# Gather stage of a two-layer graph network: additions between the maxima, one register load per group, the penalty mask on ScalarE

### Which function is being tuned?

```python
h = jnp.maximum(_layernorm(x), 0.0)
e = leaky_relu(concat([h[src], h[dst], emb_rel[edge_type]], 1) @ attn_fc_w.T @ attn_fc2_w.T)
m = segment_max(e, dst)
ex = jnp.exp(e - m[dst])
alpha = ex / segment_sum(ex, dst)[dst]
x = x + segment_sum(alpha * h[src], dst) + h @ loop_weight
```

### What does the change do?

The penalty mask is made from `mine` by ScalarE (`miss`) instead of from `wide` by VectorE. VectorE reads the 16 tile numbers of a group in one place instead of in three; the 16 additions of the group before are placed as 3, then one after each of the four maxima, then 5 before `weighs` and 4 behind it. TensorE's products follow that order, and the first four of a group now come at the end of its own step. ScalarE builds 5 matrices ahead of `miss` and `keep` and 11 behind them, and none between `shrinks` and `exps`.

```diff
-                wait(dve, spread, QUAD * (g - 1))
-                dve.tensor_scalar(other[:, s], wide[:, s], k.iota_p[:, 0:1], LOW, ALU.not_equal, ALU.mult).then_inc(others, 1)
...
+            def miss(g, r, i):                       # ScalarE
+                s = r % 2
+                act.wait_ge(minds, g + 1)
+                if isinstance(g, int) and g == 0:
+                    act.wait_ge(emptied, 1)
+                wait(act, spread, QUAD * (g - 1))
+                act.activation(other[:, s], mine[:, s], ACT.Identity, scale=-LOW, bias=low[:, 0:1]).then_inc(others, 1)
...
-            def adds(g, r, i, a, b):
+            def homes(g):
                 dve.wait_ge(shrunk, g + 1)
-                tiles = load_numbers(nc, mybir.EngineType.DVE, k.tile_row[0:1, bass.ds(g * S + a, b - a)], TILES - 1)
+                return load_numbers(nc, mybir.EngineType.DVE, k.tile_row[0:1, items(g)], TILES - 1)
...
                 masks(g, r, i)                       # VectorE
                 scores(g, r, i)
                 if then:
-                    adds(*before(g, r, i), 0, 2)
-                tops(g, r, i)
+                    tiles = homes(old)
+                    adds(old, o, tiles, 0, 3)
+                for q in range(QUAD):
+                    top_of(g, q)
+                    if then:
+                        adds(old, o, tiles, 3 + q, 4 + q)
+                runs(g, r, i)
                 if then:
-                    adds(*before(g, r, i), 2, 8)
+                    adds(old, o, tiles, 7, 12)
                 weighs(g, r, i)
                 if then:
-                    adds(*before(g, r, i), 8, S)
+                    adds(old, o, tiles, 12, S)
...
                 turn(g, r, i)                        # TensorE
+                for q, (a, b) in enumerate(((4, 5), (5, 7), (7, 8), (8, 9))):
+                    if then:
+                        sums(*before(g, r, i), a, b)
+                    values(g, r, i, q)
                 if then:
-                    sums(*before(g, r, i), 0, 2)
-                values(g, r, i)
-                if then:
-                    sums(*before(g, r, i), 2, 8)
+                    sums(*before(g, r, i), 9, 11)
                 expand(g, r, i)
                 if then:
-                    sums(*before(g, r, i), 8, S)
+                    sums(*before(g, r, i), 11, S)
+                sums(g, r, i, 0, BANKS)
...
                 put(g + 2, (r + 2) % RING)           # ScalarE
                 if then:
-                    matrices(*before(g, r, i), 0, 2)
+                    matrices(*before(g, r, i), 0, 5)
+                miss(g, r, i)
                 keep(g, r, i)
                 if then:
-                    matrices(*before(g, r, i), 2, 8)
+                    matrices(*before(g, r, i), 5, S)
                 shrinks(g, r, i)
-                if then:
-                    matrices(*before(g, r, i), 8, 11)
                 exps(g, r, i)
-                if then:
-                    matrices(*before(g, r, i), 11, S)
```

More of the change, by code:

```diff
@@ L1380, in stage_attention @@
         other = c.sb("g_other", [P, 2, S * P], BF16)
+        low = c.sb("g_low", [P, 1])
         member = c.sb("g_member", [P, SLOTS, P])
@@ L1424, in stage_attention @@
         dsts = k.item_dst_d.rearrange("(g t) e -> g (t e)", t=S)
-        READY, PER = 17, 15
+        READY, PER = 18, 15
         def items(g):
@@ L1445, in load @@
                 wait(sp, minds, g - 1)
-                wait(sp, others, g - 1)
                 sp.dma_start(wide[:, r % 2], group(dsts, g).partition_broadcast(P)).then_inc(wide_in[r % 2], 16)
@@ L1477, in _ @@
             ready(dve.memset(peak[:], 0.0))
+            ready(dve.memset(low[:], LOW))
             dve.wait_ge(tiles_in, 16)
@@ L1499, in masks @@
                 wait(dve, expanded, g - 1)
+                wait(dve, others, g - 1)
                 dve.tensor_scalar(mine[:, s], wide[:, s], k.iota_p[:, 0:1], None, ALU.is_equal).then_inc(minds, 1)
-                wait(dve, spread, QUAD * (g - 1))
-                dve.tensor_scalar(other[:, s], wide[:, s], k.iota_p[:, 0:1], LOW, ALU.not_equal, ALU.mult).then_inc(others, 1)
             def chain(g, at, op):
@@ L1516, in scores, with top_of, runs @@
                 dve.tensor_tensor(parts[:, s, :, 2], left[:], parts[:, s, :, 1], ALU.subtract).then_inc(parted, 1)
-            def tops(g, r, i):
+            def top_of(g, q):
+                dve.wait_ge(spread, QUAD * g + q + 1)
+                dve.tensor_reduce(top[:, QUAD * q:QUAD * (q + 1)], ps_v[:, q % 2].rearrange("p (t e) -> p t e", e=P),
+                                  AX, ALU.max).then_inc(topped, 1)
+            def runs(g, r, i):
                 s = r % 2
[L1520 to L1523, removed]
                 dve.wait_ge(topped, QUAD * (g + 1))
@@ L1547, in weighs, with adds @@
                 dve.tensor_tensor(weigh[:, s], score[:, :, 0], score[:, :, 1], ALU.subtract).then_inc(weighed, 1)
-            def adds(g, r, i, a, b):
+            def homes(g):
                 dve.wait_ge(shrunk, g + 1)
-                tiles = load_numbers(nc, mybir.EngineType.DVE, k.tile_row[0:1, bass.ds(g * S + a, b - a)], TILES - 1)
+                return load_numbers(nc, mybir.EngineType.DVE, k.tile_row[0:1, items(g)], TILES - 1)
+            def adds(g, r, tiles, a, b):
                 for j in range(a, b):
@@ L1555, in adds @@
                     wait(dve, added, it)
-                    acc = k.acc[:, bass.ds(tiles[j - a], 1), :].squeeze(1)
+                    acc = k.acc[:, bass.ds(tiles[j], 1), :].squeeze(1)
                     dve.scalar_tensor_tensor(acc, acc, shrink[:, r % 2, j:j + 1], ps[:, j % BANKS, 0:D + 1],
@@ L1561, in one @@
                 then = not (isinstance(g, int) and g == 0)
+                old, o = g - 1, (r - 1) % RING
                 masks(g, r, i)
@@ L1564, in one @@
                 if then:
-                    adds(*before(g, r, i), 0, 2)
-                tops(g, r, i)
+                    tiles = homes(old)
[5 more added lines that the diff above has]
+                runs(g, r, i)
                 if then:
-                    adds(*before(g, r, i), 2, 8)
+                    adds(old, o, tiles, 7, 12)
                 weighs(g, r, i)
                 if then:
-                    adds(*before(g, r, i), 8, S)
+                    adds(old, o, tiles, 12, S)
             over(dve, one)
-            adds(GS - 1, RING - 1, STEPS - 1, 0, 8)
-            adds(GS - 1, RING - 1, STEPS - 1, 8, S)
+            adds(GS - 1, RING - 1, homes(GS - 1), 0, S)
         @block.tensor
@@ L1591, in turn, with values @@
                           start=True, stop=True).then_inc(turned, 1)
-            def values(g, r, i):
+            def values(g, r, i, q):
                 s = r % 2
@@ L1596, in values @@
                 pe.wait_ge(others, g + 1)
[L1597 to L1603, removed]
+                wait(pe, topped, QUAD * g + q - 1)
+                pe.matmul(ps_v[:, q % 2], k.identb[:], other[:, s, q * 512:(q + 1) * 512], start=True, stop=False)
+                for t in range(QUAD):
+                    mm = pe.matmul(ps_v[:, q % 2, t * P:(t + 1) * P], pick[:, QUAD * q + t], table[:, s],
+                                   start=False, stop=(t == QUAD - 1))
+                mm.then_inc(spread, 1)
             def expand(g, r, i):
@@ L1626, in one @@
                 turn(g, r, i)
+                for q, (a, b) in enumerate(((4, 5), (5, 7), (7, 8), (8, 9))):
+                    if then:
+                        sums(*before(g, r, i), a, b)
+                    values(g, r, i, q)
                 if then:
-                    sums(*before(g, r, i), 0, 2)
-                values(g, r, i)
-                if then:
-                    sums(*before(g, r, i), 2, 8)
+                    sums(*before(g, r, i), 9, 11)
                 expand(g, r, i)
                 if then:
-                    sums(*before(g, r, i), 8, S)
+                    sums(*before(g, r, i), 11, S)
+                sums(g, r, i, 0, BANKS)
             over(pe, one)
-            sums(GS - 1, RING - 1, STEPS - 1, 0, S)
+            sums(GS - 1, RING - 1, STEPS - 1, BANKS, S)
         @block.scalar
```

### What does the profiler show before the change?

The page is one execution under the profiler, slowest core; times in us unless marked ns, Lnnn a source line. Parts: engine busy times, 40 slices in busy tenths (PEclk is TensorE's granted clock), DMA queues, the critical chain, the costliest instruction groups (busy, mean ns, idle before and its releaser), DMA issues. The chain is left out here.

```text
span 5955.2 us, 106380 instructions
## 1 busy us (share of the span) xinstructions
PE 3710.8 (62%) x22316; PEld 2744.5 (46%) x22317; DVE 3491.3 (59%) x9688; ACT 1825.9 (31%) x4906; POOL 3359.8 (56%) x3384
## 2 busy tenths in 40 slices
PE   2167666766666666647776546666666666666664
PEld 2145454555555555546666434444444444444442
DVE  4455555555555555558887665555555555555555
ACT  0111111111111111100001245555565555656554
POOL 1037777777777777730000077666666666666661
PEclk7587888777877888779999655555555555555555
DMA  2943333333333333347675533222222222222223
GB/s 55 239 115 90 89 89 89 89 88 90 88 88 89 89 89 90 89 119 192 195 194 158 130 81 72 66 70 67 67 70 67 67 70 68 68 68 68 69 67 100
DMA packets 493495, 572.59 MB, mean 96 GB/s; under 512 B 88101, under 2 KB 427213, under 8 KB 493204
## 3 DMA queue, kind: packets, MB, share of 16 engines
q1 hardware_dynamic: 308610, 316.03, 20.7%
q0 software_dynamic: 107328, 215.37, 14.0%
q10 hardware_dynamic: 77394, 39.72, 2.5%
HBM read 412.04 MB, written 171.56 MB: 98 GB/s over the span
## 5 line engine op out<-in xcount | busy, mean ns | idle before, releaser
L1459 POOL DMA_INDIRECT g_rows<-h_rows,g_place x1664 | 1625.4, 977 | 787.2 <-issue 460.0
L986 POOL DMA_INDIRECT message_rows<-m_rows,m_place x1664 | 1692.5, 1017 | 536.3 <-issue 469.4
L1621 PE MATMUL g_ps<-g_rows,g_member 128*128 128x129 f32 x3328 | 1072.2, 470 | 496.5 <-DVE acc L1557 317.4
L1621 PEld LDWEIGHTS g_ps<-g_rows,g_member 128*128 128x128 f32 x3328 | 790.2, 320 | 723.8 <-ACT g_member L1681 681.6
L1557 DVE SCALAR_TENSOR_TENSOR acc<-acc,g_shrink,g_ps 128x129 f32 x1664 | 580.5, 349 | 765.4 <-PE g_ps L1621 308.2
L1681 ACT ACTIVATE g_member<-g_away,g_weight,g_minus 128x128 f32<-128x128 f32 x1664 | 819.8, 493 | 60.4
L973 ACT COPY m_rows<-m_ps_rows 128x512 f32<-128x512 f32 x416 | 243.9, 586 | 1911.1 <-DMA message_rows<-m_rows,m_place 1892.3
L947 PE MATMUL m_ps_rows<-node_rows,m_member 128*128 x3328 | 640.2, 352 | 137.0 <-issue 134.4
L1676 ACT ACTIVATE g_away<-iota,dst_cols 128x128 f32<-128x128 f32 x1664 | 644.7, 387 | 0.0
L947 PEld LDWEIGHTS m_ps_rows<-node_rows,m_member 128*128 128x128 f32 x3328 | 550.4, 250 | 191.1 <-issue 190.8
L1058 PE MATMUL a_ps<-a_rows,a_pick 128*128 128x128 f32 x3552 | 455.4, 281 | 201.3 <-DVE a_pick L1032 201.3
(11 more groups left out here) (266 smaller groups left out, 4698.5 us busy)
## 6 DMA issues: line engine op xcount, KB each, us to landing
a_rows<-message_rows SPq DMA_DIRECT2D x222, 516.0 KB, 3.7
m_wide<-item_dst SPq DMA_DIRECT2D x416, 128.0 KB
g_wide<-item_dst SPq DMA_DIRECT2D x104, 512.0 KB
m_high<-item_high SPq DMA_DIRECT2D x416, 87.0 KB
message_rows<-m_rows,m_place POOLq DMA_INDIRECT x1664
g_rows<-h_rows,g_place POOLq DMA_INDIRECT x1664
message_rows<-n_zero ACTq DMA_DIRECT2D x1, 13674.0 KB, 63.0
message_rows<-n_zero SPq DMA_DIRECT2D x98, 129.0 KB, 4.4
```

The lines of the kernel that those rows point to most:

```text
L986: pool.indirect_dma_start(k.table_d[:], bass.IndirectOffsetOnAxis(place[:, r, t:t + 1], 0), rows[:, r, t, :], None, bounds_check=SPOTS - 1 ...
L1459: pool.indirect_dma_start(rows[:, r, j, 1:D + 2], None, k.h1_d[:], bass.IndirectOffsetOnAxis(place[:, r, j:j + 1], 0)).then_inc(row_in[r], 16)
L1621: pe.matmul(ps[:, j % BANKS, 0:D + 1], member[:, j % SLOTS], rows[:, r, j, 0:D + 1], start=True, stop=True).then_inc(summed, 1)
```

### What were the times without the change?

| | before |
| --- | --- |
| median of 3 runs | 5937.29 us (5936.27 to 5940.04) |
| profiled execution's own time, span | 5956.94 us, 5955.2 us |
| PE busy | 3710.8 us (62%) |
| VectorE (DVE) busy | 3491.3 us (59%) |
| GpSimd (POOL) busy | 3359.8 us (56%) |
| ScalarE (ACT) busy | 1825.9 us (31%) |
| granted TensorE clock, 4000 to 5500 us | 0.50 |

### Did it help?

Change in run time: -4.4%.

| | before | after |
| --- | --- | --- |
| median | 5937.4 us (5936.27 to 5940.04) | 5676.5 us (5666.99 to 5680.58) |
| ratio to before | | 0.956, 95% interval 0.9546 to 0.9574 |
| profiled execution's own time, span | 5956.94, 5955.2 us | 5680.01, 5678.3 us |
| a group inside a turn of the loop | 22.68 us | 20.28 us |
| the first group of a turn (one in four) | 25.57 us | 22.63 us |

The kernel is 260.9 us faster. The lengths of the groups are medians of the distances from one `g_weight` to the next in the timeline, 4000 to 5400 us; the loop holds four groups a turn, and the first of each is some 2.4 to 2.9 us longer in both kernels. Three of four groups gain 2.40 us and one gains 2.94, which is (3 x 2.40 + 2.94) / 4 = 2.54 us a group or 264 us over 104 groups. That accounts for the whole gain.

The account below looks back on a forecast made before the run. The prediction took a loop through VectorE, ScalarE and TensorE to bound the gather stage. Gains of 2.3 and 2.0 less a loss of 2.5 were summed to 1.7 us a group, 165 us taken: 5770 us, likely 5680 to 5870.

Parts of the forecast that it names:

- The loop, not one full engine, bounds the stage: Gather stage: a loop through VectorE, ScalarE and TensorE takes 22.65 us a group; GpSimd's gathers, 20.0 us, have slack.
- the sum's first term: From the weights to VectorE's first maximum, then set by ScalarE: 8.5 us instead of 10.8, a gain of 2.3 a group.
- load gone and one addition less: On VectorE: the second register load goes with its 1.66 us, one addition less before the weights; a gain of 2.0 together.
- The second term: The stretch of the maxima grows from 3.9 to about 6.5 us, by four additions and late matrices; a loss of 2.5.
- ScalarE sets the first maximum: After the change ScalarE's matrices, mask and table, then the spreading, not VectorE, set the first maximum, at 8.5 us.
- The strongest way to the other side: On TensorE, spreading queues behind products with late matrices; if each maximum waits for two, stretch 5 us longer, about 6020 us.

### Why the time came out below the range

I forecast 5770 us, between 5680 and 5870; it is 5676.5. The direction was right, and the gain of 261 us was sized at 165.

**The main cause of the gain is the register load.** Before, VectorE read six tile numbers between the running maximum and the additions, in the chain that runs from one group's weights to the next; that load took 1.42 us and held VectorE for 1.66. I had this wait in the sum, at its 1.66 us. With nothing changed but one load of 16 numbers at the group's head, the kernel went from 5952 us (the kernel before on that chip) to 5801, a gain of 151 of the 261 us, and the group inside a turn of the loop from 22.68 to 21.04 us. With the load split again, everything else as changed, 133 us were lost. With three loads kept in the kernel before, but the middle one cut from six numbers to four, it took 0.35 us and the time fell by 112 us. The new order of additions, products and matrices alone gave 70 us. With the order and the single load, but the mask on VectorE, the ratio was 0.9592. So in steps the single load brought 151 us, the order on top of it 93 (ratios 0.9748 and 0.9592), and the mask on ScalarE the last 19, to the 0.956 of the whole change. The price of a part hangs on the others: the order gave 70 us with the load split, and the mask's move about 60 us where the load was still split (ratios 0.9884 and 0.9783) and 19 where it was not.

**The loop, not one full engine, bounds the stage: right.** After the change GpSimd's gathers need 16 x 1.26 = 20.2 us of a group of 20.28, which looks like a floor. With half of the gathers left out a group was still 20.19 us and the kernel took 5675.3 us.

**The step that failed was the sum's first term, and what I did with the sum.** I had added up three terms: the first maximum comes earlier, the stretch of the maxima (from the first one to the running maximum) grows, and a register load and an addition leave the way. Term by term, for the group inside a turn that the two timelines show:

| term | forecast | measured in the trace after |
| --- | --- | --- |
| first maximum after the weights | 10.8 to 8.5 us | 10.82 to 8.06 us |
| stretch of the maxima | 3.9 to 6.5 us | 4.06 to 6.58 us |
| load gone and one addition less | -2.0 us | -2.04 us |
| sum | -1.7 us | -2.28 us |

In the first term I took 0.6 us from the weights to the matrices, counted from the start of the weights' row where the 10.8 us is counted from its end; it was 0.51. Five matrices took 4.11 us as forecast (4629.02 to 4633.13) and the mask 1.99 us against the 1.8 estimated. The Trainium skill, on the page ScalarE: Activation LUTs (section What ACT_TABLE_LOAD costs), gives 1990 ns for such an instruction with 2,048 columns and a bias read by pointer; the trace after has the same 1990 ns as the mean of 67 masks, and the estimate from 128 and 896 columns was low by a tenth. What was too large was the way from the table to the first maximum: 2.0 us, read from the kernel before, against 1.55 (4635.02 to 4636.57). Before, it was 2.04 us (4719.36 to 4721.40), and TensorE still had two products to finish ahead of the spreading:

```profile
4719.17 1.23 PE L1621 MATMUL g_ps<-g_rows,g_member 128*128 128x129 f32 x4
4719.36 0.26 ACT L1652 CAST g_table<-g_ps_t 48x128 bf16<-48x128 f32 x1 [1.34 <-PE g_ps_t L1590]
...
4720.19 0.63 PE L1599 MATMUL g_ps_v<-g_other,identb 128*128 128x512 bf16 x1
```

I counted that as the cost of the spreading itself; the change moves those products ahead.

The second term was right in size, in good part by luck: of its two reasons, additions in the stretch and products that wait for late matrices, the first cost nothing and the second little. VectorE was idle 0.74 to 1.38 us ahead of each later maximum, waiting for TensorE, so the additions did not lengthen it. With the mask back on VectorE, where the matrices come some 1.4 us earlier, the stretch was still 6.37 us. What lengthens it is that TensorE does two products, then one and one, between its spreadings: the maxima stand 2.12, 1.69 and 1.69 us apart there, against 1.08 us each before. The 0.2 us from there to 6.58 I put down to late matrices.

Two smaller errors point the same way. The three terms as written make 1.8 us, not 1.7, and 165 us was taken of them: 1.8 x 104 would have been 187. And I priced every group as one inside a turn. The first group of a turn went from 25.57 to 22.63 us and gained 0.54 us more than the others, 14 us in all: there VectorE starts its mask some 3 us later than in the others in both kernels, and after the change ScalarE builds its five matrices meanwhile.

**ScalarE sets the first maximum: right inside a turn, but by little.** After the change the spreading starts 0.13 us after the table is ready (4635.26 to 4635.39). The other way runs over VectorE's scores, register load and first addition to the fifth product, which needs the PSUM bank that this addition frees and stands ahead of the spreading. It is some 0.4 us shorter: that product starts 2.15 us ahead of the first maximum, and with the mask back on VectorE, where the table is ready early, 1.77 us were enough. That is why moving the mask back left a group inside a turn at 20.28 us: VectorE's way grew by 0.55 us, about as much as it had been the shorter one. By these rows I estimate that a quicker mask alone would bring some 0.4 us at the first maximum, with the gathers' 20.2 us close behind; no run tried it. In the first group of a turn VectorE sets it: the table is ready 8.11 us after the weights' end, and the first addition begins at 8.24 us.

**The strongest way to the other side**, spreading that queues behind products whose matrices come late until each maximum waits for two matrices, was put at a stretch 5 us longer. The queue is there, but it cost only what the second term held: the maxima are 2.33 us apart once and 1.69 us after that, and late matrices are some 0.2 us of it.

### What carries over to other kernels?

Look for register loads inside an engine's serial chain: here they appeared in the rows only as idle time, mostly put down to "issue" (1.66 us for a load of 1.42), and the line of the load itself gives the duration; move them to where the engine waits anyway. When a term is read from a row before, ask which waits of the old order lie in it, for a change of order takes them away with it. Price a loop's first group by itself: here it was 2.4 to 2.9 us longer than the others.

### What did the runs show of the hardware?

A register load on VectorE did not take longer the more numbers it read: 0.54 us for 2, 0.35 for 4, 1.19 for 5, 1.42 for 6, 1.05 for 7, 0.60 for 8 and 1.11 for 16. The loads also began at different places of the list, so what sets it is open. The Trainium skill, on the page DMA: Bandwidth & Descriptors (section Latency and other measured facts), gives `tensor_load` a floor of about 600 ns; the loads of two and four numbers lie below it, so the measurement decides.

The granted TensorE clock was 0.50 in the stage before and after (4000 to 5500 us), the lower of its two levels, although TensorE's busy time there rose from 956 to 1149 of 1500 us; no part of the gain is the clock's.
